# Weight quarters in one piece of memory each, instead of 2 KB out of every 8 KB row

### What does this kernel compute?

```python
x = x + gnn(xn, edges, W, b) + mix(xn, Wq, bq, Wk, bk, Wv, bv, Wp, bp)
sel = argmax(softmax(relu(x.mean(axis=1) @ r_w1 + r_b1) @ r_w2 + r_b2))
x = x + gqa(layernorm(x), wq[sel], wk[sel], wv[sel], wo[sel])           # 512x512 each
x = x + gnn(xn, edge_weight, edges, Wm, bm, W1, ...) + mix(xn, Wq, Wk, Wv, Wo, omega_q, omega_k)
idx_s, idx_t = argmax(route[:, :K]), argmax(route[:, K:])
x = x + cross(spatial(ln(x), sp_in_w[idx_s], sp_out_w[idx_s]), temporal(ln(x), tq_w[idx_t], ...))
x = x + gelu(ln(x) @ mlp_w1.T + mlp_b1) @ mlp_w2.T + mlp_b2
```

### Which lines change?

The host lays each weight out by quarters: instead of `[128, 4 * 512]` a weight is `[4, 128, 512]`, so that the 128 rows of 2 KB of a quarter follow one another in memory. The kernel's load of a quarter takes its source from that table. The target in SBUF, the order of the loads and all that waits for them stay as they are. Loads of other tensors are not touched.

```diff
                 if family in ("ffn", "sp", "tm"):
                     table = {"ffn": ffn_w, "sp": sp_w, "tm": tm_w}[family]
                     e = slice(choice, choice + 1) if RING_WIDTH[k] > 1 else bass.ds(index[family], 1)
-                    src = table[e, PART[part], :, c * D:(c + 1) * D].rearrange("a p n -> p (a n)")
+                    src = table[e, PART[part], c, :, :].rearrange("a p n -> p (a n)")
                 else:
-                    src = weights[STATIC.index(w), :, c * D:(c + 1) * D]
+                    src = weights[STATIC.index(w), c, :, :]
                 sp.dma_start(wraw[:, n % RAW, :], src).then_inc(raw_loaded[n % RAW], 16)
...
+    def by_quarter(w):
+
+        return np.swapaxes(w.reshape(*w.shape[:-1], DC, D), -3, -2)
...
-        "weights": np.stack([laid[w] for w in STATIC]),
+        "weights": by_quarter(np.stack([laid[w] for w in STATIC])),
...
```

More of the change, by code:

```diff
@@ L2260 @@
         "omegas": np.stack([i[m1 + "omega_q"], i[m1 + "omega_k"]]),
-        "weights": np.stack([laid[w] for w in STATIC]),
-        "ffn_w": np.stack([np.stack([chunked(i[f"{f0}wq{e}"]), chunked(heads(i[f"{f0}wk{e}"])),
-                                     chunked(heads(i[f"{f0}wv{e}"])), chunked(i[f"{f0}wo{e}"])]) for e in reversed(range(K0))]),
-        "sp_w": np.stack([np.stack([chunked(sp_in[e, j].T) for j in range(3)] + [chunked(i[f1 + "sp_out_w"][e].T)])
-                          for e in reversed(range(K1))]),
-        "tm_w": np.stack([np.stack([chunked(i[f"{f1}t{p}_w"][e].T) for p in "qkvp"]) for e in reversed(range(K1))]),
+        "weights": by_quarter(np.stack([laid[w] for w in STATIC])),
+        "ffn_w": by_quarter(np.stack([np.stack([chunked(i[f"{f0}wq{e}"]), chunked(heads(i[f"{f0}wk{e}"])),
+                                     chunked(heads(i[f"{f0}wv{e}"])), chunked(i[f"{f0}wo{e}"])]) for e in reversed(range(K0))])),
+        "sp_w": by_quarter(np.stack([np.stack([chunked(sp_in[e, j].T) for j in range(3)] + [chunked(i[f1 + "sp_out_w"][e].T)])
+                          for e in reversed(range(K1))])),
+        "tm_w": by_quarter(np.stack([np.stack([chunked(i[f"{f1}t{p}_w"][e].T) for p in "qkvp"]) for e in reversed(range(K1))])),
         "sp_cols": np.stack([np.concatenate([by_column(sp_b[e, 0]), by_column(sp_b[e, 1]),
```

### What did one profiled run look like?

How to read it: one execution, slowest core, us unless ns; L and a number is a source line. 1 busy time by engine, 2 the same in 40 slices (tenths; PEclk the granted TensorE clock), 3 DMA queues, 4 the chain that set the end, 5 groups by cost and what they waited for, 6 DMA issues and landing times. The chain is left out here.

```text
span 335.7 us, 6455 instructions
## 1 busy us (share of the span) xinstructions
PE 320.8 (96%) x2219; PEld 273.9 (82%) x2219; DVE 225.1 (67%) x426; ACT 196.7 (59%) x467; POOL 192.2 (57%) x169
## 2 busy tenths in 40 slices
PE   7999998998999999999979799999999999999996
PEld 7889886788766899977879578878899767999884
DVE  4899988758696613586596585065438888999700
ACT  3898989146994434243368993466727783575300
POOL 4778615144991572700255996384677981689900
PEclk9999999999999999999999999999999999999999
DMA  7980490039995171000048999044243551100000
GB/s 234 347 305 0 104 282 2 2 117 321 389 327 134 33 181 42 28 2 0 0 128 248 369 386 341 9 146 139 71 136 111 196 173 69 33 2 0 3 31 31
DMA packets 25842, 45.93 MB, mean 137 GB/s; under 512 B 3794, under 2 KB 3794, under 8 KB 25810
## 3 DMA queue, kind: packets, MB, share of 16 engines
q1 hardware_dynamic: 25522, 45.47, 41.5%
q10 hardware_dynamic: 288, 0.05, 0.1%
HBM read 44.99 MB, written 0.52 MB: 136 GB/s over the span
## 5 line engine op out<-in xcount | busy, mean ns | idle before, releaser
L2111 POOL TENSOR_TENSOR wl<-wraw,wh 128x512 fp32r<-128x512 f32 x120 | 162.1, 1351 | 60.8 <-ACT wh L1810 51.5
L1810 ACT ACTIVATE wh<-wraw 128x512 fp32r<-128x512 f32 (+1 forms) x136 | 78.4, 629 | 18.2 <-PE bank L570 6.9
L579 PE MATMUL bank<-XT,wh 128*128 128x256 f32 x208 | 51.8, 287 | 1.1 <-DVE wl L1256 1.1
L579 PE MATMUL bank<-XT,wl 128*128 128x256 f32 x208 | 51.0, 283 | 0.0
L579 PEld LDWEIGHTS bank<-XT,wh 128*128 128x128 f32 x208 | 39.8, 191 | 2.7 <-DVE wl L1256 1.3
L579 PEld LDWEIGHTS bank<-XT,wl 128*128 128x128 f32 x208 | 39.8, 191 | 0.0
L2101 POOL TENSOR_TENSOR rstd<-ve,half 128x1 f32<-128x1 f32 x14 | 8.3, 595 | 45.3 <-DVE ve L1206 42.0
L1869 ACT ACTIVATE PR<-bank,nmax 128x256 f32<-128x256 f32 (+1 forms) x64 | 28.8, 466 | 5.9 <-DVE nmax L1384 3.0
L586 PE MATMUL bank<-XT,wh 128*128 128x256 f32 x208 | 28.7, 283 | 0.0
L586 PEld LDWEIGHTS bank<-XT,wh 128*128 128x128 f32 x208 | 26.6, 192 | 0.0
L566 PE MATMUL bank<-wh,XT 128*128 128x512 f32 x56 | 22.9, 409 | 0.6 <-POOL wl L2111 0.6
(11 more groups left out here) (322 smaller groups left out, 715.3 us busy)
## 6 DMA issues: line engine op xcount, KB each, us to landing
wraw<-in_weights SPq DMA_DIRECT2D x88, 256.0 KB, 6.3
wraw<-in_sp_w SPq DMA_DIRECT2D x28, 256.0 KB, 4.5
wraw<-in_ffn_w SPq DMA_DIRECT2D x24, 256.0 KB, 6.1
wraw<-in_tm_w SPq DMA_DIRECT2D x16, 256.0 KB, 6.6
rslot<-in_rows SPq DMA_DIRECT2D x9, 256.0 KB, 6.8
X<-in_x SPq DMA_DIRECT2D x2, 256.0 KB, 3.2
router_w<-in_routers SPq DMA_DIRECT2D x1, 512.0 KB
out<-ZN SPq DMA_DIRECT2D x2, 256.0 KB, 2.0
```

Source lines behind the costliest of these rows:

```text
L579: mm(ps[:, f * N:(f + 1) * N], part[:, token(2 * (j % 2) + f)], src[0][:, c, :], start=begin, stop=False, skip_group_check=True)
L1810: s.activation(parts(k)[0], raw(k, choice), ACT.Copy, scale=scale).then_inc(high_done, 1)
L2111: g.tensor_tensor(lo, raw(k, choice), hi.bitcast(F32), ALU.subtract).then_inc(low_done[0], 1)
```

### How long did it take before?

| | before |
|---|---|
| measured, median of 3 | 336.93 us |
| the profiled execution | 337.46 us, span 335.7 us |
| TensorE matmul busy | 320.8 us (96%) |
| VectorE, ScalarE, GpSimd busy | 225.1, 196.7, 192.2 us |
| granted TensorE clock | 0.999 |
| read from memory | 44.99 MB |
| the main DMA queue | 25,522 packets, 45.47 MB, 41.5% of 16 engines' span |
| weight quarters loaded | 156, of 256 KB each |

### What did the forecast say?

TensorE, busy 96% of the span, was taken to set the end, with loads mattering only where their consumer stands still. Up to 0.6 us seemed winnable; the likeliest sum was 336.9 less 0.1, so 336.8 us, range 335.5 to 337.9.

### Faster or slower?

Faster: a run takes 0.68% less time than it did.

The time fell from 337.34 us (22 runs) to 335.07 us (22 runs), a ratio of 0.9932 with a 95% interval of 0.9912 to 0.9953. That is faster by 0.68%, about 2.3 us. The forecast was 336.8 us, with a range from 335.5 to 337.9 us and "within 0.3%" as the likeliest case; it started from the 336.93 us of three runs, so it forecast a fall of 0.1 us.

What follows compares the result with a forecast made beforehand.

Steps and rivals of the forecast that it cites:

- within 0.3%: Likeliest case for the whole kernel's time: 336.9 us less 0.1, within the spread of the measurement; chance 0.70.
- The packets stay the same: Weight loads: a source in one piece is still cut at every partition of the target, so the same 2 KB packets.
- a comparison of full rates taken for a comparison of loads: Contiguous x loads at 3 to 4 us move 391 GB/s, strided quarters at 12 to 20 us 394; stride is not the limit.
- 0.2 us at each of three places: Gain where the first chosen-expert quarters drain, over roughly 5 us, after routing decisions: some 0.2 us each, 0.6 us together.
- packets 5% faster: Assumed speed-up of packets while the first chosen quarters drain, giving some 0.2 us at each of three places.
- The bound by ScalarE's waits: ScalarE stands still for weight loads 3.7 + 2.9 + 1.1 us, 7.7 in all, nearly all after a routing decision.
- The one wait of TensorE that the prediction named: At the second layer's routing: 2.1 us, an example of the part of ScalarE's load waits that TensorE sees.
- The slower side: Adjacent rows make packets about 10% longer, bursts after routing decisions stretch 0.5 to 1 us each: 338.5 us; slower chance 0.12.

### Why was the prediction wrong?

Measured were 335.07 us, below the forecast of 336.8 and its range from 335.5 to 337.9. The main cause of the 2.3 us: with rows 8 KB apart, the first quarters after an idle queue land late, and behind each of the two routing decisions TensorE waits for what is made from those quarters; behind the first, the hole of 1.10 us is gone after the change. With only the expert tables changed the kernel took 335.19 us beside 338.04, a ratio of 0.9908 (0.9881 to 0.9935); with only the static table changed 338.17 us, 1.0013 (0.9982 to 1.0044). It is the distance of 8 KB that costs the time, and adjacency is not needed: the old layout with each 8 KB row padded to 10 KB took 335.03 us, 0.9916 (0.9891 to 0.9941).

**The packets stay the same: right.** The prediction expected packets of 2 KB as before; the main queue has 25,522 packets and 45.47 MB before and after.

**The step that failed: a comparison of full rates taken for a comparison of loads.** The prediction set 391 GB/s of a contiguous load beside 394 GB/s of strided quarters and concluded that the stride costs nothing. That comparison holds: the stretch from 12 to 20 us moves 391 GB/s after the change. But a consumer that stands waiting behind a decision doesn't wait for a full queue, it waits for the first loads into an empty one. There the strided layout loses: behind the first decision, the first chosen quarter landed 3.17 us after its issue before and 2.58 us after the change. The fourth landed 7.85 and 6.18 us after the issue of the first. What is late is the last of a load's sixteen completions: for that first quarter the first completion came after 2.01 us before and 2.21 us after the change, the last after 3.17 and 2.58. In a program that does nothing but load bursts of eight quarters, the eighth landed 6.3 to 6.4 us after its own issue with rows 8 KB apart, and 5.1 to 5.2 us after it with rows in one piece or 10 KB apart. A mean rate over a full queue shows none of this.

**The mis-sized term: 0.2 us at each of three places.** The prediction named the right place, the bursts of the chosen expert's quarters behind the decisions. Its size came from "packets 5% faster", for which no row stood. Five traces tell what it was. The first column is the time from ScalarE's rounding of the four query quarters behind the first decision to TensorE's first matmul at L586, which takes the chosen expert's key weights; the second, behind the second decision, the time from TensorE's first matmul with the query weights (L649) to the end of its wait for the value weights (L566):

| layout | first decision | second decision |
|---|---|---|
| before | 9.88 us | 14.38 us |
| static table alone by quarters | 10.56 | 14.19 |
| all by quarters (the change) | 8.52 | 13.64 |
| expert tables alone by quarters | 8.51 | 13.64 |
| old layout, rows padded to 10 KB | 8.53 | 13.64 |

So the change gave about 1.4 us behind the first decision and 0.7 us behind the second, 2.1 us in place of 0.6. The trace after the change gains another 0.5 us up to the first matmul of the scores (L864). This part is not shown to come from the layout: from the first matmul of L649 to that of L864 it took 17.55 us before and 16.30 after, but 16.89 us with the static table alone by quarters and 16.84 us with the padded rows.

**The bound by ScalarE's waits was no measure of the gain.** The prediction took the 7.7 us that ScalarE stands for weight loads as what could be won at most. With the 0.2 us that it left out, ScalarE waited 7.9 us for weight loads before. It still waits (who waited for whom, us in total, times, longest):

```profile
ACT wh L1810 <- DMA wraw<-in_ffn_w: 3.5, 4, 1.5
...
ACT wh L1810 <- DMA wraw<-in_sp_w: 2.3, 3, 1.5
...
ACT wh L1810 <- DMA wraw<-in_weights: 1.2, 1, 1.2
...
ACT wh L1810 <- DMA wraw<-in_tm_w: 0.8, 2, 0.5
```

These are 7.8 us. An engine that becomes free earlier waits again at the next load. What counted most was one wait out of them: in the kernel before, the 2.24 us ahead of the rounding of the chosen expert's fourth key quarter at 78.55 us, since TensorE's only hole between 72 and 84 us (1.10 us, for the `wl` made from the same quarter) stood behind it. In the kernel after, that quarter is rounded at about 76.7 us and the hole is gone. The one wait of TensorE that the prediction named, 2.1 us at the second decision, is 2.13 us in both kernels: it ends with the rounding of quarters that were fetched before the decision.

**The slower side did not come.** The prediction's way to a slower kernel was that adjacent rows send all DMA engines to the same part of memory. Adjacent rows were the faster ones here. Whether the engines meet in memory with rows 8 KB apart is not shown.

**The same effect at larger distances.** The Trainium skill, page "DMA: Bandwidth & Descriptors", section "Latency and other measured facts", reports lower rates of copies at row pitches that are large powers of two (207 GB/s at 512 KiB, 103 at 4 MiB). At 4 MiB a pad of 4 KiB gave the full 214 GB/s and a pad of 192 B no gain; streams that alias on memory channels are offered there as an unverified inference. The runs here agree in kind (a pad of 2 KB on 8 KB rows gives back everything, 335.03 us), and differ in size: in bursts of loads alone the cost appears at 4 KB already (eighth quarter 5.96 us after its issue, with 5.16 in one piece), it arises within the first loads of a burst, and a pad of 256 B on rows of 8 KB gave back two thirds (5.56 us, with 6.41 unpadded). No run here shows the mechanism inside the memory.

### What carries over to other kernels?

Where a load is on the path because its address depends on a decision, judge a layout by the time from issue to landing of the first loads into an idle queue, not by the rate of a full one. For a load that takes 2 KB from each row, try one piece, or a pad that breaks the power of two, in place of rows 4, 8 or 16 KB apart: beside 8 KB, one piece and rows padded to 10 KB landed the eighth quarter of a burst about 1.2 us sooner. Only 8 KB was tried inside a whole kernel. Only loads that somebody waits for repay it: here the expert tables gave all of the gain, and the 88 static quarters none that could be seen.

### What did the runs show of the hardware that was not expected?

The cost of the distance is a matter of starts. In steady flow the layout before is not slower: it moves 394 GB/s from 12 to 20 us, where the layout after moves 391, and 390 GB/s in a second full stretch of the kernel before:

```profile
80.00:92.00 12.00, 12.00 (x85) 10.21 (x86) 9.35 (x16) 10.91 (x26) 10.95 (x9) 1.00 1.05 390
```

In the bursts of loads alone, too, rows 8 KB apart fell 1.0 to 1.2 us behind by the fifth load and no further by the eighth. From the packets in the trace, those of 2 KB have a median of 84 ns in both kernels. The difference is in the slow ones: 100 of 21,888 took over 600 ns before and 47 after, 15 over 1,000 ns before and none after. Why they are slow is not shown.

A second thing moves single executions by nearly as much as the change does. In the profiled execution of the kernel with only the expert tables changed, the granted clock was halved (to the lower level of 1.2 GHz) for 6.8 us ahead of the second decision, in a stretch where TensorE mostly runs filler matmuls beside short dependent steps of the router:

```profile
160.00:166.00 6.00, 5.84 (x37) 5.48 (x36) 2.54 (x11) 1.44 (x4) 1.82 (x3) 0.72 0.00 0
163.00:170.00 7.00, 7.00 (x38) 6.62 (x37) 3.18 (x13) 3.86 (x8) 0.00 (x0) 0.54 0.00 0
```

Its lead over the kernel before was 2.05 us at 113.9 us of its span and gone at 171.3 us, where the first matmul of L649 starts (171.21 us before). This execution took 336.75 us, with a mean clock of 0.990, beside 335.19 us in the median. The profiled executions before and after the change had the full clock there.

The gain is not made of this. Of the 22 executions after the change, the nine with a mean clock of 0.990 or less took 336.2 to 337.7 us (median 336.73), the thirteen with 0.993 or more 334.4 to 335.9 us (median 334.69). Of 22 executions of the kernel before, those that the two partial layouts and the padding were set beside, the medians of the same two groups are 339.09 and 337.35 us. At a like clock the change is worth 2.4 to 2.7 us.
